# Expert and attention rows added to the output in memory inside the loop, instead of a recombination after it

### What does this kernel compute?

```python
xn = layernorm(x)
# attention: 16 heads of 16, RMS norm of q and k, keys in a causal window of 64
q, k = rmsnorm(xn @ wq + bq) * qn_w, rmsnorm(xn @ wk + bk) * kn_w
attn = softmax(masked(q @ k.T / 4) + log(fitness)) @ v @ wo + bo
# experts: 8 of 256 -> 1024 -> 256, two per token, the 16384 rows sorted by expert
# and cut into 8 equal chunks
w = softmax(top2(xn @ Wr.T));  rev = argsort(expert_of_row) // 2
eo = gelu(xn[rev].chunks @ W1) @ W2
ffn = zeros.at[rev].add(eo * w_sorted)
out = x + attn + ffn
```

### What was edited?

The output tensor is first filled with x by a copy from memory to memory. In the loop each unit's rows are multiplied by their weights as they leave PSUM and added to the output in memory by indirect transfers that accumulate. A row is a token's first or its second; each unit is sent twice, once with the weights of the first rows and zeros elsewhere, once with those of the second rows, the zero rows aimed at tokens that don't appear in that transfer. A pass waits for the one before it to land, and the gather for two units ahead is issued between the two. The attention's rows are added eight tiles at a time, once per expert. The routing weights travel as two more columns of the stored normalised rows, which are stored once the weights are known. The inverse root moves from a power on GpSimd to a logarithm and an exponential on ScalarE with a refinement step on VectorE. Buffers whose size leaves a remainder of at most 32 bytes modulo 64 are followed by a gap of 32 bytes. The loads of x in the loop, the store of expert rows and the recombination go.

```diff
+    xn_rows = nc.dram_tensor("normed_rows", [N, ROW], F32).ap()
...
-            return ctx.enter_context(nc.sbuf_tensor(name, shape, dt))
+            tensor = ctx.enter_context(nc.sbuf_tensor(name, shape, dt))
+            size = prod(shape[1:]) * (2 if dt == BF16 else 4)
+            if 0 < size % LINE <= LINE // 2:
+                ctx.enter_context(nc.sbuf_tensor(name + "_gap", [P, LINE // 8], F32))
+            return tensor
...
+        yab = side[:, 0, :].rearrange("p (w n d) -> p w n d", w=2, n=US)
...
-            for g in range(NG):
-                sp.wait_ge(s["xn_low"], g + 1)
-                sp.wait_ge(s["xn_high"], g + 1)
-                sp.dma_start(xn_t[:, g * G4:(g + 1) * G4, :], xn_all[:, g * G4:(g + 1) * G4, :]).then_inc(s["xn_written"], 16)
+            for k in range(INIT):
+                sp.dma_start(out_flat[k], x_flat[k]).then_inc(s["out_begun"], 16)
...
+            sp.wait_ge(s["xn_high"], NG)
+            sp.wait_ge(s["weighted"], 1)
+            for g in range(NG):
+                sp.dma_start(xn_t[:, g * G4:(g + 1) * G4, :], xn_all[:, g * G4:(g + 1) * G4, :]).then_inc(s["xn_written"], 16)
...
-                sp.dma_start(xres[:, :], xt[:, bass.ds(t, 1), :]).then_inc(s["xres_loaded"], 16)
...
-            def rms_norm(t, base):
-                wait("ss_ready", t + 1)
-                step(nc.gpsimd.tensor_scalar(rms[:, :], ss[:, :], 1.0 / DH, RMS_EPS, ALU.mult, ALU.add), base)
-                step(nc.gpsimd.tensor_tensor(rms[:, :], rms[:, :], minus_half[:, :].to_broadcast([P, 2 * H]),
-                                             ALU.pow), base)
+            def rms_norm(t):
                 pool.wait_ge(s["qw_ready"], t + 1)
+                pool.wait_ge(s["rms_ready"], t + 1)
...
+            def factors(u):
+                wait("xg_loaded", (u + 1) * (16 * US))
+                nc.gpsimd.tensor_tensor(factor.rearrange("p (w n) -> p w n", w=2), xg[:, :, D:ROW].rearrange("p n w -> p w n"),
+                                        second[:, bass.ds(u, 1), :, :].rearrange("p o w n -> p (o w) n"), ALU.mult).then_inc(s["factor_ready"], 1)
+            def next_places(u, which, name):
+                nc.gpsimd.tensor_copy(places[which][:, :], target[:, bass.ds(u, 1), which, :].rearrange("p o n -> p (o n)")
+                                      ).then_inc(s[name], 1)
+            def add_rows(which, name):
+                for n in range(US):
+                    nc.gpsimd.indirect_dma_start(
+                        out=out_rows, out_offset=bass.IndirectOffsetOnAxis(ap=places[which][:, n:n + 1], axis=0),
+                        in_=yab[:, which, n, :], in_offset=None, compute_op=ALU.add).then_inc(s[name], 16)
+            def add_attention(first_tile, tiles):
+                nc.gpsimd.dma_start(ot[:, bass.ds(first_tile, tiles), :], xn_all[:, bass.ds(first_tile, tiles), 0:D],
+                                    accum_op=ALU.add).then_inc(s["attn_added"], 16)
...
+            def turn(i, done=None, first=False, ahead=2):
+                wait("s_ps", i + 1)
                 nc.gpsimd.tensor_copy(kT[:, :, 0:WIN], kT[:, :, P:P + WIN]).then_inc(s["khalo_ready"], 1)
                 if ahead >= 1:
                     squares(i + 1)
+                if not first:
+                    wait("second_added", i * (16 * US))
+                next_places(i, 1, "second_free")
+                if done is not None:
+                    wait("acc_done", i + 1)
+                    add_attention(*done)
+                if ahead >= 1:
+                    rms_norm(i + 1)
                 if ahead >= 2:
                     stage(i + 2)
+                def rows_two_ahead():
+                    wait("y_evicted", i + 2)
+                    if ahead >= 1:
+                        factors(i + 1)
+                    if ahead >= 2:
+                        next_toks(i + 2)
+                        wait("gT_ps", i + 2)
+                        wait("factor_ready", i + 2)
+                        gather(i + 2)
+                if done is not None:
+                    first_tile, tiles = done
+                    rows_two_ahead()
+                    wait("attn_added", 16 * NE if ahead == 0 else first_tile * (16 // UE) + 16)
+                wait("first_free", i + 1)
+                wait("first_evicted", i + 1)
+                add_rows(0, "first_added")
+                if done is None:
+                    rows_two_ahead()
+                wait("first_added", (i + 1) * (16 * US))
+                if ahead >= 1:
+                    next_places(i + 1, 0, "first_free")
+                wait("second_free", i + 1)
+                add_rows(1, "second_added")
+            turn(0, first=True)
+            with pool.Fori(1, UE) as i:
+                turn(i)
+            with pool.Fori(1, NE - 1) as e:
+                turn(e * UE, done=((e - 1) * UE, UE))
+                with pool.Fori(1, UE) as j:
+                    turn(e * UE + j)
+            turn(NT - UE, done=(NT - 2 * UE, UE))
+            with pool.Fori(NT - UE + 1, NT - 2) as i:
+                turn(i)
+            turn(NT - 2, ahead=1)
+            turn(NT - 1, done=(NT - UE, UE - 1), ahead=0)
+            wait("second_added", NT * (16 * US))
+            wait("acc_done", NT + 1)
+            add_attention(NT - 1, 1)
...
+            def root_start(t):
+                act.wait_ge(s["ss_ready"], t + 1)
+                nc.scalar.activation(log_ms[:, :], ss[:, :], ACT.Ln, bias=eps[:, :], scale=1.0 / DH).then_inc(s["log_ready"], 1)
+                act.wait_ge(s["log_ready"], t + 1)
+                nc.scalar.activation(rms[:, :], log_ms[:, :], ACT.Exp, scale=-0.5).then_inc(s["root_begun"], 1)
+            nc.scalar.preload_act_table_set("natural_log_exp_and_others")
+            root_start(0)
...
+                    if u == ROOT_AT and ahead:
+                        root_start(t + 1)
...
-                nc.scalar.activation(warm[:, :], minus_half[:, :], ACT.Exp)
+                nc.scalar.preload_act_table_set("natural_log_exp_and_others")
...
-            for g in range(GROUPS):
-                act.wait_ge(s["combined"], g + 1)
-                nc.scalar.dma_start(ot[:, g * GT:(g + 1) * GT, :], ost[:, g % OUT]).then_inc(stored[g % OUT], 16)
...
-            for r in range(2):
-                dve.wait_ge(raw_loaded[r], 16 * 2 * NE)
-            for g in range(GROUPS):
-                dve.wait_ge(gathered[g % OUT], (g // OUT + 1) * 16)
-                if g >= OUT:
-                    dve.wait_ge(stored[g % OUT], (g // OUT) * 16)
-                for n in range(GT):
-                    tile = g * GT + n
-                    last = V.scalar_tensor_tensor(ost[:, g % OUT, n, :], gath(g)[:, n, 0, :], wtop[:, 0, tile:tile + 1],
-                                                  xn_all[:, tile, :], ALU.mult, ALU.add)
-                step(last, cur[0])
-                for n in range(GT):
-                    tile = g * GT + n
-                    last = V.scalar_tensor_tensor(ost[:, g % OUT, n, :], gath(g)[:, n, 1, :], wtop[:, 1, tile:tile + 1],
-                                                  ost[:, g % OUT, n, :], ALU.mult, ALU.add)
-                last.then_inc(s["combined"], 1)
...
+            def row_weights(base):
+                dve.wait_ge(s["gap_exp"], 1)
+                n = slice(0, NT)
+                step(V.tensor_scalar(w1[:, n], gap_e[:, n], 1.0, None, ALU.add), base)
+                step(V.reciprocal(w0[:, n], w1[:, n]), base)
+                step(V.tensor_tensor(w1[:, n], w0[:, n], gap_e[:, n], ALU.mult), base)
+                step(V.tensor_tensor(m0[:, n], w0[:, n], w1[:, n], ALU.subtract), base)
+                step(V.tensor_tensor(swap[:, n], swap[:, n], m0[:, n], ALU.mult), base)
+                V.tensor_tensor(xn_all[:, n, D], w1[:, n], swap[:, n], ALU.add)
+                V.tensor_tensor(xn_all[:, n, D + 1], w0[:, n], swap[:, n], ALU.subtract).then_inc(s["weighted"], 1)
...
+            def half_squares(t):
+                dve.wait_ge(s["ss_ready"], t + 1)
+                V.tensor_scalar(half_ms[:, :], ss[:, :], 0.5 / DH, 0.5 * RMS_EPS, ALU.mult, ALU.add).then_inc(s["half_ready"], 1)
+            def refine_root(t):
+                dve.wait_ge(s["half_ready"], t + 1)
+                dve.wait_ge(s["root_begun"], t + 1)
+                step(V.tensor_tensor(root_t[:, :], half_ms[:, :], rms[:, :], ALU.mult), cur[0])
+                step(V.tensor_tensor(root_t[:, :], root_t[:, :], rms[:, :], ALU.mult), cur[0])
+                V.scalar_tensor_tensor(rms[:, :], root_t[:, :], 1.5, rms[:, :], ALU.subtract, ALU.mult).then_inc(s["rms_ready"], 1)
...
                 if b == 0:
                     hi_lo_x(0)
+                    row_weights(base)
...
+            step(V.tensor_scalar(place_i, place_of, 1, None, ALU.bitwise_and), base)
+            V.tensor_copy(tok_f, tok_of[:, :])
+            step(V.tensor_copy(sec_f, place_i), base)
+            sec3 = sec_f.rearrange("p (u n) -> p u n", n=US)
```

(152 more changed lines are left out.)

41 lines of the change are left out of this document (19 added, 22 removed).

### Where does the old version spend its time?

One profiled execution on the slowest core, in us unless ns is written; L12 is line 12 of the kernel. 1 busy time (PEld: TensorE's weight loads), 2 busy tenths in 40 slices (PEclk: granted clock), 3 DMA queues, 4 the chain that ended last, 5 costly groups with the idle time before them and its releaser, 6 DMA issues.

```text
span 1447.4 us, 42805 instructions
## 1 busy us (share of the span) xinstructions
PE 1303.7 (90%) x15407; PEld 1219.0 (84%) x15408; DVE 1092.0 (75%) x1950; ACT 1039.5 (72%) x3316; POOL 959.3 (66%) x925
## 2 busy tenths in 40 slices
PE   5757999999999999999999999999999999999900
PEld 5736999899998999898989999899989998999800
DVE  7696777877777777877777777777787777777688
ACT  4655777878787787877787788787777778777700
POOL 6306777777777777776777777777777777777500
PEclk8968999999999999999999999999999999999955
DMA  9601112110121112111120112111111112011099
GB/s 302 237 0 55 38 36 65 59 36 29 33 94 33 33 36 65 54 36 35 60 65 29 33 36 86 37 36 36 59 61 36 33 62 66 30 34 36 27 339 361
DMA packets 68557, 102.67 MB, mean 71 GB/s; under 512 B 7592, under 2 KB 50096, under 8 KB 68528
## 3 DMA queue, kind: packets, MB, share of 16 engines
q1 hardware_dynamic: 47536, 60.33, 12.5%
q0 software_dynamic: 12288, 33.57, 7.4%
q10 hardware_dynamic: 8704, 8.39, 1.7%
HBM read 68.71 MB, written 33.55 MB: 71 GB/s over the span
## 4 chain that ended last, share of the span: by engine, by line
PE 74%; DVE 8%; issue 7%; DMA 4%; ACT 3%; POOL 3%; SPq 1%; DVEq 0%; POOLq 0%; ACTq 0%
PE hidden_ps L1067 23%; PE ffn_ps L1119 18%; PE attn_ps L967 12%; PE scores_ps L1105 4%; PE scores_ps L1147 4%; PE scores_ps L1126 3%; DMA out_dram<-raw 3%; ACT scratch L565 3%; PE scores_ps L1059 2%; PE scores_ps L1134 2%; PE hidden_ps L1053 2%; DVE scratch L787 1%; PE ffn_ps L1010 1%; POOL xy L420 1%; PE hidden_ps L996 1%
## 5 line engine op out<-in xcount | busy, mean ns | idle before, releaser
L565 ACT ACTIVATE scratch<-scores_ps,nmax 128x64 f32<-128x64 f32 x1024 | 303.7, 350 | 75.4 <-DVE nmax L840 75.4
L400 POOL TENSOR_TENSOR rms<-rms,minus_half 128x32 f32<-128x32 f32 x64 | 349.4, 5459 | 5.3
L1067 PE MATMUL hidden_ps<-gTh,w1h 128*128 128x256 f32 x1024 | 309.8, 303 | 1.5 <-issue 1.5
L1119 PE MATMUL ffn_ps<-w2h,hh 128*128 128x256 f32 x1024 | 289.0, 282 | 0.0
L1067 PE MATMUL hidden_ps<-gTl,w1h 128*128 128x256 f32 x1024 | 287.1, 280 | 0.0
L1067 PE MATMUL hidden_ps<-gTh,w1l 128*128 128x256 f32 x1024 | 286.8, 280 | 0.0
L1119 PE MATMUL ffn_ps<-w2h,hl 128*128 128x256 f32 x1024 | 283.2, 277 | 0.0
L1119 PE MATMUL ffn_ps<-w2l,hh 128*128 128x256 f32 x1024 | 283.1, 277 | 0.0
L565 ACT ACTIVATION_READ_ACCUMULATOR scratch<-scores_ps,nmax 128x1 f32 x1024 | 250.2, 244 | 0.0
L1067 PEld LDWEIGHTS hidden_ps<-gTh,w1h 128*128 128x128 f32 x1024 | 193.6, 189 | 14.3 <-issue 14.3
L760 DVE TENSOR_TENSOR hl<-hf,hh 128x512 fp32r<-128x512 f32 x256 | 181.1, 707 | 17.7 <-ACT hh L542 17.7
(11 more groups left out here) (182 smaller groups left out, 2997.6 us busy)
## 6 DMA issues: line engine op xcount, KB each, us to landing
raw<-in_L_ffn_W_dram SPq DMA_DIRECT2D x32, 512.0 KB, 4.0
xn_all<-in_L_attn_x_dram SPq DMA_DIRECT2D x16, 512.0 KB, 8.8
normed_rows<-xn_all SPq DMA_DIRECT2D x16, 512.0 KB, 6.4
xres<-in_L_attn_x_dram SPq DMA_DIRECT2D x64, 128.0 KB, 2.0
side<-expert_rows SPq DMA_DIRECT2D x16, 512.0 KB, 5.6
out_dram<-raw ACTq DMA_DIRECT2D x32, 256.0 KB, 6.0
hf<-expert_rows SPq DMA_DIRECT2D x8, 512.0 KB, 5.7
xy<-expert_rows SPq DMA_DIRECT2D x8, 512.0 KB, 5.7
```

The lines of the kernel that those rows point to most:

```text
L400: step(nc.gpsimd.tensor_tensor(rms[:, :], rms[:, :], minus_half[:, :].to_broadcast([P, 2 * H]), ALU.pow), base)
L565: ex = nc.scalar.activation(e_sb[:, jj * DC + ag % DC, ag // DC, :], S[:, jj, ag * P:ag * P + WIN], ACT.Exp, bias=nmax[:, u:u + 1], accum_ ...
L1067: return MM(HB[:, q % 2, (f % 2) * UNIT:(f % 2 + 1) * UNIT], (w1h, w1l, w1h)[k][:, c, f * P:(f + 1) * P], (gTh, gTh, gTl)[k][:, c, :], sta ...
L1119: last = MM(FM[:, n * D:(n + 1) * D], h[:, c, rows], w[:, c, :], start=(c == 0 and k == 0), stop=(c == FCH - 1 and k == 2))
```

### How fast was the old version?

| | |
|---|---|
| median of 3 runs | 1452.94 us (1449.91 to 1454.57) |
| profiled execution's own time, and its span | 1449.2 us, 1447.4 us |
| busy, share of the span: TensorE, VectorE, ScalarE, GpSimd | 90%, 75%, 72%, 66% |
| mean granted TensorE clock | 0.957 of full speed |
| moved by DMA, mean over the span | 102.67 MB, 71 GB/s |

### What was predicted before the run?

The prediction took the loop to be bound by TensorE, working 589.0 of 600 us. It summed 1452.9 - 66 (stage after the loop) + 12 (last additions) + 10 (start) = 1409 us, range 1388 to 1436 us.

### Did it help?

Run time went up by 0.67%.

The changed kernel takes 1463.54 us (median of 5 runs, 1459.84 to 1465.96) against 1453.41 us before: ratio 1.0067, 95% interval 1.0045 to 1.0090. It is slower, by some 10 us. The profiled execution's span went from 1447.4 to 1462.3 us.

A forecast was written before the change was run, and what follows sets the result against it.

The forecast's parts named there:

- The stage after the loop: Behind the attention, the recombination's about 66 us go; last additions on GpSimd's queue take an estimated 12 us instead.
- The start: Before the first gather, the normalised rows' store waits for routing weights; with added index arithmetic, an estimated 10 us more.
- The loop: In 64 turns, GpSimd's two issues and two waits replace a 5.46 us power and still fit; nothing added.
- The strongest way to slower: Accumulating transfers land in 6 us or more, GpSimd's waits outlast a turn: about 1475 us; slower given 0.07.

### Why was the prediction wrong?

The main cause: once per expert the attention's transfer of 1 MB takes 9.5 us to land, the first additions are held for it and for the gather in front of them, and GpSimd, which works through its queue in order, hands that delay to the next turn's squares, on which ScalarE now stops in the middle of its exponentials: behind the first transfer for 5.4 us, and TensorE for 4.7 us. Seven turns take 25.3 to 26.6 us instead of 19.1, 46.5 us in all; with these seven transfers left out (and with them the attention of the first 56 tiles) the kernel took 1419.8 us instead of 1463.5.

- The stage after the loop: the prediction took 66 us away and put 12 us of last additions in their place. Measured 65.9 and 14.5 us. Nearly right; the 14.5 hold the last turn's two passes one behind the other (two issues of some 1.6 us and 3.7 us to land, each), of which the first had begun 3.4 us earlier, and the last tile, since the last turn too waits for its transfer.
- The start: an estimated 10 us more, from a store of 27.7 us that waits for the routing weights at 86 us and so ends near 113 us, and from index arithmetic. The store began at 85.6 us, and the first expert rows left PSUM 10.1 us later than before. The sum was right, its parts with some luck: 27.7 us was the time of 15 of the store's 16 pieces, the first gather waited for the landing until 116.4 us and went out at 117.6 instead of 110.3 us, so the store made 7.3 us of it where 113 us gives 2.7; the tokens to gather were ready before, at 109.7 us.
- The loop: GpSimd loses a power of 5.46 us, gains two issues and two waits for landings, "that still fits a turn", and nothing was added. This step failed: measured 56.1 us more. It weighed GpSimd's work in an ordinary turn, where it does fit (12.7 us busy of 19.35). VectorE gained 1.24 us there, not under 1, and had 4 us to spare. The transfer that only every eighth turn has was left out of the sum, though the change shows the wait for it directly in front of the first additions. A queue that fits on average was taken for a queue that delays nobody; what stands behind the wait in the same queue (the squares), and who waits for that at once (ScalarE in its exponentials; before, the root was GpSimd's own), was not followed.
- The strongest way to slower, 1475 us, named accumulating transfers that land after 6 us and a chain on GpSimd longer than a turn, and priced it as 1 us on each of 64 turns. The additions land in 3.9 us, not 6, and ordinary turns fit; it was 6.6 us in seven turns.
- That it is the wait and the order, not the bytes, is shown three ways: with the same transfers sent to another buffer and the additions not held for them, 1418.8 us; with the gather put back behind the first additions, 1449.6 us; with the key copy and the squares put ahead of the second additions and everything else kept, 1435.2 us, which is 1% faster than before the change. The Trainium skill, DMA: Bandwidth & Descriptors, Rules for kernel authors, says that beside an accumulating transfer another's write to the same bytes can be lost, and that the earlier transfer has to be waited for; by that the wait can be placed elsewhere, not dropped. No run here shows the loss, since no kernel left that wait out where the bytes are the same.
- Taken together: the predicted 1409 us, 46.5 us in seven turns and 9.6 in the other turns make 1465 us; 1463.5 was measured.
- Still open are the 0.22 us of an ordinary turn, 19.35 against 19.13 us, some 10 us of the total. Nearly all lies in the expert product, whose 48 matmuls take 5.66 instead of 5.47 us at the same granted clock of 1.00 (the chain of waits, after and then before):

```profile
346.75 5.66 PE ffn_ps L1184 x48
```

```profile
309.17 5.47 PE ffn_ps L1119 x48
```

Both paces occur in both kernels: before the change one product of 64 runs at the slow one, and in the changed kernel five of 64 run at the fast one, among them the product at 1414.08 us, 5.46 us. Leaving out the gaps between the buffers didn't bring the fast one back, nor did leaving out the seven transfers. What sets it was not found.

### What carries over to other kernels?

Work that comes once in several turns has to be costed in its own turn: find what it holds up in its engine's queue, and then who waits for the next instruction behind it. On an in-order queue that both moves data and computes, put the wait for a landing behind the short instructions that other engines wait for; here that alone was worth 25 to 28 us of 44. And a value that is moved to another engine makes that engine wait at the place where it is computed: the root, once a step of GpSimd's own work, now stops ScalarE's exponentials when its input is late. How much of the loss a root behind the last exponential, or back on GpSimd, would have spared was not tried.

### What did the runs show of the hardware?

- An accumulating indirect transfer of 128 rows of 1 KB took GpSimd 1.6 us to issue where a plain gather or scatter took 1.07 us, and landed after 3.9 us in the median where the plain scatter took 2.5 us.
- Additions issued 4.3 to 5.0 us behind a transfer of 1 MB on the same queue, which took 9.3 to 9.7 us to land, landed 0.5 to 0.7 us after it, in 5.2 to 5.8 us instead of a median of 3.8; those issued 2 us later took 3.9 to 4.6 us. This was seen in all seven turns of the run that sent the transfers to a buffer of their own, and cost no time there.
- TensorE ran the same 48 matmuls at one of two paces, 5.47 or 5.66 us, at the same granted clock of 1.00.
